# A new prologue and first turn, and VectorE block transposes for the heads' sums, in a fused transformer block

**Trace summary.** The page is one execution under the profiler, slowest core; times in us unless marked ns, Lnnn a source line. Parts: engine busy times, 40 slices in busy tenths (PEclk is TensorE's granted clock), DMA queues, the critical chain, the costliest instruction groups (busy, mean ns, idle before and its releaser), DMA issues.

```text
span 342.3 us, 10586 instructions
## 1 busy us (share of the span) xinstructions
PE 312.3 (91%) x4116; PEld 144.8 (42%) x4116; DVE 232.5 (68%) x648; ACT 274.1 (80%) x312; POOL 52.5 (15%) x98
## 2 busy tenths in 40 slices
PE   7977858799998999999999999999998998889997
PEld 7963213144234433543354425442442233223576
DVE  5991596868885797768776887688846573433355
ACT  3326967998988899889988998989889997999511
POOL 7701050041002300050004100410021010200020
PEclk9996998999999999999999999999999999999999
DMA  5353112321215113231404130311221123000000
GB/s 156 109 156 124 32 34 79 114 90 63 66 60 156 35 58 101 63 92 61 123 14 139 61 106 17 124 61 53 70 95 61 33 94 114 13 2 3 33 1 31
DMA packets 21717, 24.77 MB, mean 72 GB/s; under 512 B 2096, under 2 KB 17712, under 8 KB 21680
## 3 DMA queue, kind: packets, MB, share of 16 engines
q1 hardware_dynamic: 20544, 23.06, 21.6%
q10 hardware_dynamic: 1136, 1.21, 1.1%
HBM read 15.36 MB, written 8.65 MB: 70 GB/s over the span
## 4 chain that ended last, share of the span: by engine, by line
PE 57%; ACT 20%; issue 12%; DVE 7%; ACTq 2%; DMA 1%; POOL 0%; POOLq 0%; DVEq 0%
PE oacc L928 24%; ACT probs L772 18%; PE side L855 17%; PE scores L913 8%; PE side L848 4%; PE scores L809 1%; PE scores L1021 1%; ACT osb L736 1%; DMA parts_dram<-parts 1%; DVE qk_c L1107 1%; ACTq L423 1%; ACT th L731 1%; DVE v_c L1107 1%; PE side L1021 1%; DVE ht L1164 0%
## 5 line engine op out<-in xcount | busy, mean ns | idle before, releaser
L772 ACT ACTIVATE probs<-scores 128x1536 f32<-128x1536 f32 (+1 forms) x256 | 248.4, 1025 | 38.0 <-PE scores L913 28.9
L928 PE MATMUL oacc<-probs,vaug 128*32 128x512 f32 x1024 | 138.3, 612 | 6.2 <-ACT osb L736 2.7
L913 PE MATMUL scores<-qst,kst 32*128 32x512 f16 x512 | 51.2, 389 | 13.8 <-ACT probs L772 10.7
L582 POOL TENSOR_SCALAR ve<-mv 128x4 f32<-128x4 f32 (+1 forms) x17 | 4.0, 235 | 230.4 <-DVE v_c L1107 136.2
L913 PEld LDWEIGHTS scores<-qst,kst 32*128 32x128 f16 x512 | 13.1, 91 | 57.2 <-ACT probs L772 44.6
L928 PEld LDWEIGHTS oacc<-probs,vaug 128*32 128x32 f32 x1024 | 20.4, 108 | 39.3 <-ACT probs L772 27.8
L855 PE MATMUL side<-x2T_parts,gu_parts 128*32 128x512 f16 x504 | 33.6, 379 | 0.7 <-DVE x2T_parts L1307 0.4
L1107 DVE SCALAR_TENSOR_TENSOR qk_c<-side,rs,wqkv 128x128 f32<-128x128 f32 x64 | 17.9, 344 | 15.2 <-PE side L855 14.9
L855 PEld LDWEIGHTS side<-wqkv,xT 128*32 128x32 f32 x736 | 21.5, 113 | 15.0 <-issue 13.4
L855 PEld LDWEIGHTS side<-x2T_parts,gu_parts 128*32 128x32 f16 x504 | 14.1, 96 | 29.6 <-issue 18.9
L855 PE MATMUL side<-wqkv,xT 128*32 128x128 f32 x736 | 25.2, 279 | 1.0 <-issue 1.0
(11 more groups left out here) (171 smaller groups left out, 320.1 us busy)
## 6 DMA issues: line engine op xcount, KB each, us to landing
parts_dram<-parts SPq DMA_DIRECT2D x15, 256.0 KB, 2.5
qst<-parts_dram SPq DMA_DIRECT2D x15, 256.0 KB, 2.7
kst<-parts_dram SPq DMA_DIRECT2D x15, 256.0 KB, 3.0
x_in<-in_x SPq DMA_DIRECT2D x8, 256.0 KB, 3.3
x_res<-in_x SPq DMA_DIRECT2D x8, 256.0 KB, 3.5
parts_dram<-parts SPq DMA_DIRECT2D x15, 128.0 KB, 1.9
xT<-in_xT SPq DMA_DIRECT2D x7, 256.0 KB, 3.4
out_dram<-y SPq DMA_DIRECT2D x7, 256.0 KB, 2.1
```

The costliest lines, as they stand in the source:

```text
L772: act.activation(out, src, ACT.Exp).then_inc(exp_done, 1)
L913: last = pe.matmul(scores[:, j if j < TRIPLE else TRIPLE + u % 2, :], kst[r, g, kt * P:(kt + 1) * P], qst[r, g, :], start=True, stop=True)
L928: last = pe.matmul(oacc[STRIP * j:STRIP * (j + 1), :], vaug[:, kt, NG * g + j, :], probs[:, kt, j, :], start=first, stop=last_of_half)
```

**Timings so far.**

| | before |
|---|---|
| time, median of 3 | 344.26 us (343.06 to 344.77) |
| profiled execution | 344.02 us, its span 342.3 us |
| TensorE busy in the span | 312.3 us (91%) |
| ScalarE busy | 274.1 us (80%) |
| VectorE busy | 232.5 us (68%) |
| GpSimd busy | 52.5 us (15%) |
| 156 to 192 us: TensorE, ScalarE, VectorE busy | 35.14, 32.59, 28.12 us |
| 20 to 30 us: the same, TensorE's granted clock | 5.13, 3.29, 5.28 us; 0.82 |
| 45 to 55 us: the same, TensorE's granted clock | 6.66, 5.93, 6.78 us; 0.83 |

**Task.**

```python
# x: 8 sequences of 512 rows x 128; 16 heads of 8 columns; everything float32
def attn(x):
    q, k, v = x @ Wq + bq, x @ Wk + bk, x @ Wv + bv      # each split into 16 heads of 8
    q, k, v = (layernorm_over_the_8(t) * scale + bias for t in (q, k, v))
    probs = softmax(einsum('bqhd,bkhd->bhqk', q, k) * 8 ** -0.5)
    return einsum('bhqk,bkhd->bqhd', probs, v) @ Wo + bo
def ffn(x):                                              # integer weights / 127, 384 hidden
    return (silu(x @ wg.T) * (x @ wu.T)) @ wd.T
x = x + attn(layernorm(x))
x = x + ffn(layernorm(x))
```

**Patch.** Second sequence: its q and k are projected in the prologue (`f_q`, `f_k`) and its x is loaded into the still unused tile `y`. The rows of shifts are filled on ScalarE instead of GpSimd, and sooner. Stores and loads of the first sequence's parts for k go from ScalarE's queue to SyncE's. In the first turn all squares are on VectorE, and `a_v`, `a_rq`, `a_rk`, `e_q`, `e_k` are the only side pieces. The float16 weights of the gated layer are prepared by ScalarE and VectorE instead of GpSimd.

Heads' sums: VectorE's block transpose (each 32x32 block by itself) reads `oacc` straight into `sums_t`, the division works on that layout, and one more block transpose makes `onT`. The pieces `OT0`, `OT1`, `onT` and all copies of `oacc` are gone; the rows of Wo are laid out on the host in the new order of channels.

```diff
 TRIPLE = NG - 1
 HC = HD + 1
 NO = 2
+PAIR = NU // NT // NO
+NB = S // STRIP
 SLOTS = 4
 SHIFT_SLOT = SLOTS - 1
 SHIFT_UNITS = (2.0 ** 15, 2.0 ** 5, 1.0)
 PLACES = [[(0, 0, 1, 2), (1, 0, 2, 2)], [(0, 2, 1, 1), (1, 1, 1, 1)]]
 WARM_UP = 7
-WARM_NORM = 25
-WARM_AGAIN = 14
-WARM_FIRST = 4
+WARM_NEXT = 10
+WARM_AGAIN = 11
+WARM_FIRST = 9
 WARM_UNIT = 4
-WARM_LAST = {"osb": 2, "on": 2, "x2n": 11, "x2T": 3}
+WARM_LAST = {"on": 8, "x2n": 11, "x2T": 3}
 STACK_DMAS = 2
 W_KS = ([0], [1, 2])
-SIDE = {0: ["a_v"], 1: ["b_OT1"], 2: ["a_rq", "b_onT"], 3: ["b_Wo"], 4: ["a_rk"], 5: ["e_q"], 6: ["e_k"], 7: ["b_x2T"],
-        8: ["b_g0"], 9: ["b_u0"], 10: ["b_g1"], 11: ["b_g2", "b_u1"], 12: ["c_OT0"], 13: ["b_u2"],
-        14: ["b_d0"], 15: ["b_d1"]}
-BANK = {"a_v": 1, "b_OT1": 0, "a_rq": 0, "b_onT": 1, "b_Wo": 1, "a_rk": 0, "e_q": 0, "e_k": 1, "b_x2T": 0, "b_g0": 1,
-        "b_u0": 0, "b_g1": 0, "b_g2": 1, "b_u1": 0, "c_OT0": 1, "b_u2": 1, "b_d0": 0}
-FIRST_SIDE = {1: ["f_q"], 2: ["f_k"], 4: ["a_v"], 8: ["a_rq"], 9: ["a_rk"], 10: ["e_q"], 11: ["e_k"], 12: ["c_OT0"]}
-BANK.update({"f_q": 0, "f_k": 1})
+SIDE = {0: ["a_v"], 1: ["a_rq"], 3: ["a_rk"], 4: ["b_Wo"], 5: ["e_q"], 6: ["e_k"], 7: ["b_x2T"],
+        8: ["b_g0"], 9: ["b_u0"], 10: ["b_g1"], 11: ["b_u1"], 12: ["b_g2"], 13: ["b_u2"], 14: ["b_d0"], 15: ["b_d1"]}
+BANK = {"a_v": 1, "a_rq": 0, "a_rk": 1, "b_Wo": 0, "e_q": 1, "e_k": 0, "b_x2T": 1, "b_g0": 1, "b_u0": 0, "b_g1": 1,
+        "b_g2": 1, "b_u1": 0, "b_u2": 0, "b_d0": 0}
+FIRST_SIDE = {1: ["a_v"], 5: ["a_rq"], 6: ["a_rk"], 7: ["e_q"], 8: ["e_k"]}
+BANK.update({"f_q": BANK["e_q"], "f_k": BANK["e_k"]})
 SECOND_HALVES = {"b_d1": "b_d0"}
-PHASES = {"first": "face", "loop": "abce", "near": "abc", "last": "bc"}
-TURNS_AHEAD = {"e": 2, "f": 1, "a": 1, "c": 0, "b": -1}
+PHASES = {"first": "fae", "loop": "abe", "near": "ab", "last": "b"}
+TURNS_AHEAD = {"e": 2, "f": 1, "a": 1, "b": -1}
 IN_SUMS = ("a_v", 0)
-IN_SCORES = ("a_rk", 0)
-ELSEWHERE = (IN_SUMS, IN_SCORES)
-PROLOGUE = [("e_q", -2), ("e_k", -2), ("a_v", -1), ("a_rq", -1), ("a_rk", -1)]
+IN_SCORES = (("a_rq", 0), ("a_rk", 0))
+ELSEWHERE = (IN_SUMS, *IN_SCORES)
+PROLOGUE = [("e_q", -2), ("e_k", -2), ("a_v", -1), ("f_q", 0), ("f_k", 0), ("a_rq", -1), ("a_rk", -1)]
 def slots_of(phase):
...
                         eng.dma_start(stack[r:P:SLOTS, 0, :], parts[0:STRIP, part, which, :]).then_inc(group_loaded, 16)
         def own_store(eng, which, part):
+            if which == 1:
+                eng.wait_ge(part_done, part + 1)
             for w, slot, step, n in PLACES[part]:
...
             src = parts_d[which].rearrange("(c q) r s -> (q r) c s", c=NG)
             eng.dma_start(stack[:, 1, :], src[:, 1, :]).then_inc(stackA_loaded, 16)
+        def x_of(b):
+            return y if isinstance(b, int) and b == 1 else x_in
...
-            load_res(0)
             sp.wait_ge(shift_filled, 2)
             for which, stack in ((0, qst), (1, kst)):
                 sp.dma_start(parts_d[which, :, SHIFT_SLOT, :], shift_fill[:, which, :]).then_inc(shift_stored, 16)
                 sp.dma_start(stack[SHIFT_SLOT:P:SLOTS, 0, :], shift_fill[0:STRIP, which, :]).then_inc(group_loaded, 16)
+            load_res(0)
+            load_x(2)
             for part in range(2):
                 own_stack(sp, 0, part, qst)
             for part in range(2):
-                own_store(sp, 0, part)
-            load_second_group(sp, 0, qst)
-            load_x(2)
+                for which in range(2):
+                    own_store(sp, which, part)
+            for which, stack in ((0, qst), (1, kst)):
+                load_second_group(sp, which, stack)
...
                 pool.wait_ge(shift_step, 8)
                 pool.tensor_tensor(out=shift_col[:, 0:1], in0=shift_col[:, 0:1], in1=shift_col[:, 2:3], op=ALU.add)\
                     .then_inc(shift_step, 1)
-                pool.wait_ge(shift_step, 9)
-                pool.tensor_copy(shift_fill[:, 1, :], shift_col[:, 0:1].broadcast_to((P, S))).then_inc(shift_filled, 1)
             shift_units()
+            shift_column()
             norm_power(0, mv1, ve1, rs1, mv1_done, ve1_done, rs1_done)
...
             norm_power(1, mv1, ve1, rs1, mv1_done, ve1_done, rs1_done)
             def turn(i, phase):
...
-            for k, wT in enumerate((wgT, wuT)):
-                pool.wait_ge(wT_copied, k + 1)
-                pool.tensor_copy(gu_parts[:, k, 0, :, :], wT[:, :, :]).then_inc(gu_high, 1)
-                pool.wait_ge(gu_high, k + 1)
-                pool.tensor_tensor(out=gu_parts[:, k, 1, :, :], in0=wT[:, :, :], in1=gu_parts[:, k, 0, :, :],
-                                   op=ALU.subtract).then_inc(gu_low, 1)
             pool.wait_ge(bo2_done, 1)
...
                     act.activation(dst[:, :, :], src[:, :, :], ACT.Copy, scale=factor).then_inc(wT_copied, 1)
+                for k, src in enumerate((wg_i, wu_i)):
+                    act.activation(gu_parts[:, k, 0, :, :], src[:, :, :], ACT.Copy, scale=INT_UNIT).then_inc(gu_high, 1)
+            def shift_row():
+                act.wait_ge(shift_step, 9)
+                act.activation(shift_fill[:, 1, :], shift_col[:, 0:1].broadcast_to((P, S)), ACT.Copy)\
+                   .then_inc(shift_filled, 1)
...
             act.wait_ge(qk_aff_done, 1)
             act.wait_ge(r_filled, 1)
-            act.activation(qk_f[:, 0, :], side[:, BANK["a_rq"], :], ACT.Identity, scale=q_aff[:, 0:1], bias=q_aff[:, 1:2])\
+            own_q = bank_of("a_rq", 0)
+            act.activation(parts[:, 0, 0, :], own_q, ACT.Identity, scale=q_aff[:, 0:1], bias=q_aff[:, 1:2])\
...
+            act.activation(qk_f[:, 0, :], own_q, ACT.Identity, scale=q_aff[:, 0:1], bias=q_aff[:, 1:2])\
                .then_inc(own_q_affine, 1)
-            act.activation(parts[:, 0, 0, :], side[:, BANK["a_rq"], :], ACT.Identity, scale=q_aff[:, 0:1],
-                           bias=q_aff[:, 1:2]).then_inc(own_q_high, 1)
             act.wait_ge(vc_done, 1)
             act.activation(v_sq[:, :, :], v_c[:, :, :], ACT.Square).then_inc(vsq_done, 1)
             for part in range(2):
                 own_stack(act, 1, part, kst)
-            for part in range(2):
-                own_store(act, 1, part)
-            load_second_group(act, 1, kst)
-            FIRST_SQUARES_AT = {3: (1, 0), 4: (1, 1), 10: (2, 0), 11: (2, 1)}
-            TANH_AT = {8: 0, 10: 1, 11: 2}
+            TANH_AT = {8: 0, 10: 1, 12: 2}
             def turn(i, phase):
...
                         act.activation(out, src, ACT.Exp).then_inc(exp_done, 1)
-                    if u == 0 and "b" in PHASES[phase]:
-                        copy_o(i - 1, 1)
-                    if u == NU // NO and phase in ("first", "last"):
-                        copy_o(i, 0)
-                    if phase == "first" and u in FIRST_SQUARES_AT:
-                        square(*FIRST_SQUARES_AT[u])
                     if "b" in PHASES[phase] and u in TANH_AT:
...
-            act.wait_ge(OT_filled, NO * (B - 1) + 1)
-            for cols in half_cols:
-                act.activation(osb[:, cols], oacc[:, cols], ACT.Copy).then_inc(osb_done, 1)
             for half, cols in enumerate(half_cols):
...
-                    pe.wait_ge(osb_done, NO * b + int(what[2]) + 1)
-                    transposes(bank, lambda t: osb[:, t * P:(t + 1) * P]).then_inc(OT_filled, 1)
-                elif what == "onT":
-                    pe.wait_ge(on_done, NO * (b + 1))
-                    transposes(bank, lambda t: on[:, t, :]).then_inc(onT_filled, 1)
                 elif what == "Wo":
                     pe.wait_ge(onT_done, b + 1)
...
                 if first:
-                    at_least(pe, osb_done, NO * i + g // 2)
+                    at_least(pe, sums_taken, NO * i + g // 2)
...
-                    keep_warm(WARM_NORM, scores[:, 0, 0:P])
+                if name == "f_q":
+                    keep_warm(WARM_NEXT, scores[:, 0, 0:P])
                 piece(name, turn_before, occupant_in_prologue(k))
             keep_warm(WARM_AGAIN, scores[:, 0, 0:P])
             output_bias_product()
...
-            keep_warm(WARM_LAST["osb"], scores[:, 0, 0:P])
+            keep_warm(WARM_LAST["on"], scores[:, 1, 0:P])
             pe.wait_ge(y_done, B - 1)
-            for half, tiles in enumerate(half_tiles):
-                pe.wait_ge(osb_done, NO * (B - 1) + 2 + half)
-                transposes(OTs[half], lambda t: osb[:, t * P:(t + 1) * P], tiles).then_inc(OT_filled, 1)
-            keep_warm(WARM_LAST["on"], scores[:, 0, 0:P])
-            for half, tiles in enumerate(half_tiles):
...
                                       ALU.subtract, ALU.mult).then_inc(done, 1)
             def ln1_stats(b):
-                norm_stats(b, x_in, stats1, mv1, lambda: dve.wait_ge(x_loaded, 16 * (b + 1)), stats1_done, mv1_done)
+                def ready():
+                    if x_of(b) is y:
+                        dve.wait_ge(second_x_loaded, 16)
+                        dve.wait_ge(ve1_done, 1)
```

(220 more changed lines are left out.)

10 lines of the change are left out of this document (1 added, 9 removed).

**Estimate beforehand.** TensorE was taken to set the pace of the steady turns, with units without a side piece bound by the exponentials. Seven turns 7, start 2 and first turn 5.5 us sum to 14.5, from 344.3 to 329.8; predicted 330 us, range 324 to 337.

**Effect.** Faster: a run takes 3.8% less time than it did.

| | before | after |
|---|---|---|
| time, median | 344.0 us (343.06 to 344.77) | 330.83 us (329.73 to 331.15) |
| ratio, 95% interval | | 0.9617 [0.9595, 0.9639] |
| profiled span | 342.3 us | 328.8 us |

The median before is of four executions here; the one ahead of the prediction is of the first three. The ratio is the time after over the time before. In the experiments it is taken over executions of the kernel before that were measured beside the run, with a median of 344.11 us, or of 344.26 us in "One group in the empty unit" and "The stores for k on ScalarE's queue again".

The account below looks back on a forecast made before the run.

Parts of the forecast that it names:

- Steady turns: Seven turns: three transpose groups off TensorE and ScalarE's copy of the sums gone save 1.0 us a turn, 7 us.
- The price of a block transpose: VectorE: each costs about a copy of the same 128x512 (692 ns), three about 2.1 us a turn.
- VectorE's load: Each turn: three block transposes against two copies and half of eight small divides given up; load about even.
- The rival of the prediction: Block transpose out of PSUM costs three copies, VectorE bounds turns, seven grow by 2 us each: 351 us; slower 0.04.
- Its wait of TensorE for the freed accumulator: In the 351 us case, TensorE waits at both halves of each turn until the accumulator is freed.
- Start: Before the first turn: store issues move from ScalarE's queue to SyncE, first exponential no longer waits at 26.49; 2 us.
- First turn: 41.7 us falls to some 36: second sequence's q and k ready earlier, three pieces fewer; 5.5 us.
- TensorE's old wait for the second sequence's head norm: First turn, between 38 and 55 us: TensorE waits for VectorE's head norm; earlier q and k shorten the turn.
- The tail: End of the kernel: two hops between engines traded for VectorE's transposes; gain nothing.

Follow-up runs that it names:

- One group in the empty unit: Changed kernel with one group of four identity transposes put back on TensorE in unit 2 of turns 1 to 6: 330.52 us, ratio 0.9612.
- The stores for k on ScalarE's queue again: Changed kernel with the first sequence's k stores and the load of k's second group back on ScalarE's queue: 332.16 us, ratio 0.9665.

**Why the prediction was right in its sum, and where its terms were off.**

The main cause of the 13.2 us (344.0 to 330.83): TensorE lost work in units where it was the bound, and the start and the first turn lost a wait each, ScalarE's for DMA stores (2.2 us) and TensorE's for the head norm (2.83 us). By the traces, 1.8 us of the gain lie ahead of the first exponential, 4.4 in the first turn, 6.3 in the seven turns behind it and 1.0 in the tail. With the block transposes alone the kernel took 338.05 us, so they account for 6.1 us. The other 7.2 us are what is left for the new prologue and first turn, which did not run by themselves.

**Steady turns: the mechanism held, the size was 0.77 us a turn, not 1.0.** The prediction said that removed transposes save only in units where TensorE is behind the exponentials. Three groups of four transposes (about 0.5 us each, two of them 1.02 us in the chain of waits) and ScalarE's copy went in each turn; turns 3 to 6 shrank from 36.13 to 35.36 us. With three such groups put back, in units that have a piece of TensorE's work already, the turn took 1.48 us more (340.21 us in all). With one group put into a unit without a piece it took 0.05 us more (330.52 us in all). In the kernel before, one of the three groups stood in unit 12, which took 1.95 us with it, at the floor of 1.94: taking it away could give next to nothing. ScalarE's copy, put back as mere work, cost 0.07 us a turn; what TensorE's wait for the old copy had cost, and what the new order of the pieces is worth, no run shows apart.

**The price of a block transpose: right.** It was estimated by VectorE's copy of the same 128x512, 692 ns, and measured 713 ns out of PSUM and 701 ns out of SBUF. VectorE's load stayed nearly even, as said (28.2 and 28.6 us a turn). The rival of the prediction, a price of three copies that would have made VectorE the bound (351 us), was wrong from its first step. Its wait of TensorE for the freed accumulator did come, once, in the first turn, and from VectorE's order instead of the price. The Trainium skill (VectorE: DVE Perf Modes, "The three transpose paths") says that VectorE transposes 32x32 blocks only, not a whole 128x128; the kernel lives with that because a head's sums stand in one strip of 32 rows, and the rows of Wo are reordered on the host.

**Start: right.** The stores and loads for k moved to SyncE's queue, and the first exponential came at 24.73 us instead of 26.49, 1.76 us for a forecast of 2. In the five kernels measured with the stores for k on SyncE's queue it came at 24.4 to 25.4 us, so the gain is 1.1 to 2.1 us. The scores themselves came no sooner, 24.69 us for 24.31, so the sooner rows of shifts show no gain of their own. ScalarE's queue had waited for stores to land before it could issue a load, with its scores ready for 2.2 us. With those issues back on that queue the first exponential starts at 25.67 us, 1.2 us behind its ready scores, and the kernel takes 332.16 us, 1.3 us more. In its profiled execution 1.05 us of the delay had reached the ninth unit of the first turn, and some 0.8 us more came behind TensorE's stop, where its clock rose again later.

**First turn: the step that was mis-sized.** The forecast was 36 us from 41.7, and 37.24 came out. TensorE's old wait for the second sequence's head norm went, as said: before, it stood 2.83 us until 49.8 us for `qk_n`, and now q and k of that sequence are normed by 35.3. What was not foreseen is the wait that the other half of the change brought in: `oacc` is now emptied by VectorE, which works in order, and in the first turn that step stood behind the centring and the squares of the third sequence. TensorE stood 3.66 us. With that one instruction moved ahead the first turn took 33.14 us and the kernel 326.53, 4.3 us less, and nothing of it came back in the next turn. So the first turn without the stop was 3 us shorter than forecast, and the stop, with the lower clock behind it, added 4.1 us that were not forecast. That 37.24 came out near 36 is in part luck.

**The tail: forecast as nothing, it gave 1.0 us.** The prediction took VectorE's transposes as an even trade for two hops between engines. In the kernel before, the copy on ScalarE, TensorE's transposes, the division, transposes again and a copy took 2.79 us from the end of the last product with v (322.79 us) to the first product with Wo (325.58). VectorE alone, with block transposes in their place, took from 310.30 to 312.12 us, 1.82 us, for the first half. The hops between engines were not a fair trade for the transposes but the longer way. From the last exponential to the end it is 19.6 us for 20.6, and 19.6 us too with the transposes alone.

**Not foreseen, and open.** Turn 2 lost 1.8 us, 1.1 more than the steady turns, with the whole change and only 0.7 with the transposes alone. The 1.1 us lie in its first unit, where TensorE stood 1.00 us in the kernel before and 0.79 us with the transposes alone, in the middle of a projection and with nothing shown that would release it. So they belong to the 7.2 us of the new prologue and first turn. Nothing in the prediction covers that, and the cause is open; without it the span would have lost 12.4 us. Terms too high by 0.24 us (start), 1.06 (first turn) and 0.7 (seven turns at 6.3 with turn 2's extra) and one too low by 1.0 gave 13.5 us of span for 14.5 forecast: the sum came out closer than the terms deserve.

**What to carry to other kernels.**

Removed work counts only in the units where its engine is behind: list the time of each unit against the floor set by the other engine, and multiply by those above it, not by the number of turns. When the emptying of an accumulator moves to an engine that works in order, look up what stands ahead of it in every phase, the first turn above all, where the order is a different one. A compute engine's queue that must wait for a DMA before it can issue the next one holds back its compute, here by 1.2 us behind ready scores; give such issues to a queue with nothing else to do.

**What the runs showed of the hardware that had not been expected.**

Some VectorE instructions took up to three times as long while GpSimd worked. In the first turn of the kernel before, VectorE's square of 128x192 (L1164) took 1.18 us beside GpSimd's `v_sq`, against 0.36 in the other turns, and the steps behind it were slower beside GpSimd's work on `gu_parts`. The timelines of VectorE (42 to 49 us) and of GpSimd (the same) in the kernel before:

```profile
43.53 1.18 DVE L1164 TENSOR_TENSOR ht<-hy 128x192 f32<-128x192 f32 x1
44.75 0.54 DVE L1166 TENSOR_TENSOR ht<-ht,hv 128x192 f32<-128x192 f32 x1
45.32 0.86 DVE L1168 TENSOR_SCALAR ha<-ht 128x192 f32<-128x192 f32 x1
...
46.79 0.96 DVE L1176 SCALAR_TENSOR_TENSOR hy<-ha,hy 128x192 f32<-128x192 f32 x1
47.78 0.36 DVE L1178 TENSOR_TENSOR ht<-hy 128x192 f32<-128x192 f32 x1
```

```profile
43.46 1.04 POOL L588 TENSOR_TENSOR v_sq<-v_c 128x512 f32<-128x512 f32 x1
44.45 0.63 POOL L685 CAST gu_parts<-wgT 128x384 f16<-128x384 f32 x1
45.16 0.91 POOL L687 TENSOR_TENSOR gu_parts<-wgT,gu_parts 128x384 f16<-128x384 f32 x1
...
46.63 0.91 POOL L687 TENSOR_TENSOR gu_parts<-wuT,gu_parts 128x384 f16<-128x384 f32 x1
```

As soon as GpSimd is done, at 47.5 us, the instructions take 0.36 us again. The changed kernel does this stage at 31 to 35 us, on 128x128, with GpSimd idle, and the same steps take 0.29 us. It has the long instructions in other places: its cast of 128x1024 took 1.43 us beside `v_sq` at 39.8 us and 0.68 otherwise, and one product of `on_t` took 1.11 us beside `v_sq` at 242.5 us and 0.43 otherwise. By the traces this is still a coincidence in time; no run took GpSimd's work away by itself. The Trainium skill (GPSIMD Engine Reference, "1. Specifications") says that the two engines share their SBUF interfaces, and that VectorE's instructions with two SBUF inputs or in a two-port mode contend. The rows of two inputs fit (0.54 us for 0.36, and the square, 1.18); the row of L1168 has one input and took 0.86 us for 0.26, and which mode it ran in no run here shows.

TensorE's stop in the first turn also cost its clock. In the changed kernel the granted clock was 1.00 from 44 to 47 us, with no matmul in them, and 0.57 from 47 to 51 us, a mean over its two levels (1.2 and 2.4 GHz); the eight products of unit 8 took 1.91 us instead of 1.06. With the stop gone the clock stayed at 1.00 from 47 to 51 us. The Trainium skill (TensorE: Matmul & The Clock Gate, "What's actually happening") describes a gate that passes a part of the pulses by how busy the array has been, and the rows agree.
